# L1 attention: who makes the key units of a score tile, with GpSimd as a third maker

**Trace summary.** How to read it: one execution, slowest core, us unless ns; L and a number is a source line. 1 busy time by engine, 2 the same in 40 slices (tenths; PEclk the granted TensorE clock), 3 DMA queues, 4 the chain that set the end, 5 groups by cost and what they waited for, 6 DMA issues and landing times. The chain is left out here.

```text
span 7380.2 us, 225051 instructions
## 1 busy us (share of the span) xinstructions
PE 6908.1 (94%) x90952; PEld 4768.1 (65%) x90952; DVE 5660.2 (77%) x7705; ACT 5228.4 (71%) x4511; POOL 358.3 (5%) x382
## 2 busy tenths in 40 slices
PE   8786999999999999999999999999998688999978
PEld 7785666666666666666666666666665465555565
DVE  1126999999999999999999999999996544444425
ACT  1114998999899899889989989998994223555511
POOL 0001111000000100000010000001000000000000
PEclk6557999999999999999999999999997557999968
DMA  1101110111011011101101101110110000000010
GB/s 40 34 14 34 37 41 28 33 41 37 27 38 41 25 36 42 32 30 42 38 25 37 42 25 36 41 36 27 41 39 6 3 0 3 13 13 6 13 62 7
DMA packets 113223, 214.65 MB, mean 29 GB/s; under 512 B 21041, under 2 KB 37068, under 8 KB 112015
## 3 DMA queue, kind: packets, MB, share of 16 engines
q1 hardware_dynamic: 111962, 191.59, 8.7%
q0 software_dynamic: 320, 9.44, 0.6%
HBM read 174.91 MB, written 21.36 MB: 27 GB/s over the span
## 5 line engine op out<-in xcount | busy, mean ns | idle before, releaser
L1324 PE MATMUL l_score<-l_unit,l_sel 128*32 128x288 f32 x67584 | 4297.8, 408 | 62.6 <-DVE l_unit L1040 38.3
L1171 ACT ACTIVATE l_unit<-l_q,l_xdup 128x2304 f32<-128x2304 f32 x1920 | 4118.6, 2209 | 115.7 <-PE l_score L1324 79.4
L1324 PEld LDWEIGHTS l_score<-l_unit,l_sel 128*32 128x32 f32 x67584 | 2802.3, 109 | 1409.9 <-issue 336.0
L1040 DVE TENSOR_SCALAR l_unit<-l_q,l_xdup 128x2304 f32<-128x2304 f32 x2304 | 3229.6, 1409 | 65.6 <-PE l_score L1324 63.4
L1082 DVE SCALAR_TENSOR_TENSOR l_wide_acc<-l_row,l_minus_k,l_wide_acc 128x576 f32<-128x576 f32 x1512 | 1217.1, 808 | 0.0
L1905 DVE TENSOR_REDUCE mq_mx<-mq_wide 128x1 f32<-128x576 f32 (+1 forms) x320 | 241.9, 756 | 349.5 <-PE mq_wide L1973 349.1
L1947 ACT COPY mq_pt<-mq_turned 128x512 f32<-128x512 f32 (+1 forms) x320 | 173.9, 543 | 317.5 <-PE mq_turned L1997 311.0
L904 POOL TENSOR_TENSOR l_vbs<-l_vb,l_bvb 128x64 f32<-128x64 f32 x288 | 213.5, 742 | 3648.6 <-PE l_score L1348 3510.1
L1195 ACT ACTIVATE l_e<-l_e,l_vb 128x576 f32<-128x576 f32 x288 | 223.0, 774 | 181.1 <-DVE l_e L1093 163.6
L1203 ACT COPY l_at<-l_turn 128x512 f32<-128x512 f32 x288 | 166.8, 579 | 155.7 <-PE l_score L1348 134.6
L1953 ACT ACTIVATE mq_p<-mq_wide,mq_nmx 128x576 f32<-128x576 f32 (+1 forms) x320 | 237.9, 743 | 39.5 <-DVE mq_nmx L1907 39.5
(11 more groups left out here) (350 smaller groups left out, 5154.7 us busy)
## 6 DMA issues: line engine op xcount, KB each, us to landing
l_row<-q_scratch SPq DMA_DIRECT2D x512, 288.0 KB
q_scratch<-l_signed_q SPq DMA_DIRECT2D x72, 144.0 KB, 4.1
fno_w_modes<-in_f_modes POOLq DMA_DIRECT2D x4, 2304.0 KB, 15.1
mo_cr<-ctx_scratch SPq DMA_DIRECT2D x8, 1152.0 KB, 5.4
ctx_scratch<-mq_c_out SPq DMA_DIRECT2D x16, 512.0 KB, 3.3
fno_lhs<-fno_spec SPq DMA_DIRECT2D x64, 72.0 KB, 2.0
ctx_scratch<-mq_c_out SPq DMA_DIRECT2D x8, 128.0 KB, 3.2
out_dram<-res SPq DMA_DIRECT2D x4, 256.0 KB, 3.7
```

Source lines behind the costliest of these rows:

```text
L1040: nc.vector.tensor_scalar(unit[:, (KEYS * p + g) % RING, :, :].rearrange("p a t -> p (a t)"), q[:].rearrange("p a t -> p (a t)"), xdup[:, ...
L1171: nc.scalar.activation(unit[:, (KEYS * p + g) % RING, :, :].rearrange("p a t -> p (a t)"), q[:].rearrange("p a t -> p (a t)"), ACT.Relu, b ...
L1324: last = mm(score[32 * j:32 * j + 32, 2 * (p % 3) + half, 0:288], sel[:, j, 15 - g:47 - g], unit[:, (KEYS * p + g) % RING, j, 288 * half:2 ...
```

**Starting point.**

| what | before |
|---|---|
| median of 3 | 7368.54 us (7339.82 to 7386.39) |
| profiled execution | 7381.92 us, its span 7380.2 us |
| TensorE matmul busy | 6908.1 us, 94% |
| VectorE busy | 5660.2 us, 77% |
| ScalarE busy | 5228.4 us, 71% |
| GpSimd busy | 358.3 us, 5% |
| GpSimd, one memset of 2304 elements a partition | 2.0 us |
| unit matmuls (L1324) | 67584 records, mean 408 ns |

**Reference program.**

```python
k = x[:, :, None, :] * wk[None, None]
# scores [b, s, t, h] = -sum_w |q[b,s,h,w] - k[b,t,h,w]| / sqrt(w)
a = _l1_scores(q, k)
a = jnp.concatenate([a, jnp.zeros((b, 1, t, h), a.dtype)], axis=1)
a = jax.nn.softmax(a, axis=1)[:, :t]
bf = jnp.einsum('bsdh,bshw->bdhw', a, vf)
bb = jnp.einsum('bdsh,bshw->bdhw', a, vb)
o = (bf + bb).sum(axis=2).reshape(b, t, d)
```

**Change tried.** A table of letters now says who makes which unit. In the 30 phases from 1 to 30 of each sequence the unit of key 3 goes from ScalarE (a) to GpSimd (p); VectorE's units (v) and the phases 0, 31 and 32 stay as they were. GpSimd counts its units in a semaphore of its own, waits for the ring slot like the others, and issues the unit at key 3, ahead of its staging work at key 5. TensorE waits for the maker's semaphore.

```diff
-    def by_vector(p):
+    def makers(p):
         if p in (0, 31, 32):
-            return [g not in (2, 5, 8, 11, 14) for g in range(KEYS)]
+            return "vvavvavvavvavvav"
         if p % 2:
-            return [g % 2 == 0 for g in range(KEYS)]
-        return [g not in (1, 3, 5, 8, 10, 12, 14) for g in range(KEYS)]
+            return "vavpvavavavavava"
+        return "vavpvavvavavavav"
...
+            def unit_of(b, p, g):
+                if p == 1:
+                    wait_apart(pool, (s_w, NW), s_q, 2 * b + 2)
+                wait_apart(pool, (s_w, NW), s_use, KEYS * PHASES * b + (KEYS * p + g + 1 - RING))
+                nc.gpsimd.tensor_scalar(unit[:, (KEYS * p + g) % RING, :, :].rearrange("p a t -> p (a t)"), q[:].rearrange("p a t -> p (a t)"),
+                                        xdup[:, KEYS * p + g:KEYS * p + g + 1], 0.0, ALU.add, ALU.max).then_inc(s_up, 1)
+
             def batch(b, first):
                 for p in range(PHASES):
+                    made = makers(p)
                     for g in range(KEYS):
+                        if made[g] == "p":
+                            unit_of(b, p, g)
...
                 if not first:
                     v.wait_ge(s_ua, units["a"][-1] * b)
                     v.wait_ge(s_uv, units["v"][-1] * b)
+                    v.wait_ge(s_up, units["p"][-1] * b)
...
-                        if mine[g]:
-                            vs += 1
-                            wait_apart(pe, (s_w, NW), s_uv, units["v"][-1] * b + vs)
-                        else:
-                            us += 1
-                            wait_apart(pe, (s_w, NW), s_ua, units["a"][-1] * b + us)
+                        who = made[g]
+                        sums[who] += 1
+                        wait_apart(pe, (s_w, NW), {"v": s_uv, "a": s_ua, "p": s_up}[who], units[who][-1] * b + sums[who])
```

More of the change, by code:

```diff
@@ L724, in l1_stage @@
     assert len(order) == TILES
-    def by_vector(p):
+    def makers(p):
         if p in (0, 31, 32):
-            return [g not in (2, 5, 8, 11, 14) for g in range(KEYS)]
+            return "vvavvavvavvavvav"
         if p % 2:
-            return [g % 2 == 0 for g in range(KEYS)]
-        return [g not in (1, 3, 5, 8, 10, 12, 14) for g in range(KEYS)]
-    units = {"v": [0], "a": [0]}
+            return "vavpvavavavavava"
+        return "vavpvavvavavavav"
+    units = {"v": [0], "a": [0], "p": [0]}
     for p in range(PHASES):
-        n = sum(by_vector(p))
-        units["v"].append(units["v"][-1] + n)
-        units["a"].append(units["a"][-1] + KEYS - n)
+        for who in units:
+            units[who].append(units[who][-1] + makers(p).count(who))
     steps = [0] * (PHASES + 1)
@@ L806, in l1_stage @@
         s_vbs = sem("backward_values_staged")
-        s_uv = sem("units_v"); s_ua = sem("units_a"); s_use = sem("units_summed"); s_sub = sem("score_ready"); s_e = sem("exp")
+        s_uv = sem("units_v"); s_ua = sem("units_a"); s_up = sem("units_p"); s_use = sem("units_summed"); s_sub = sem("score_ready"); s_e = sem("exp")
         s_z1 = sem("z1"); s_rz = sem("rz"); s_p = sem("probs"); s_t = sem("turned"); s_ata = sem("at_a"); s_atv = sem("at_v")
@@ L1033, in batch @@
                 for p in range(PHASES):
-                    mine = by_vector(p)
+                    made = makers(p)
                     at_keys = step_keys(p)
                     for g in range(KEYS):
-                        if mine[g]:
+                        if made[g] == "v":
                             if not (first and p == 0 and g < RING):
@@ L1164, in batch @@
                 for p in range(PHASES):
-                    mine = by_vector(p)
-                    us = units["a"][p]
+                    made = makers(p)
                     for g in range(KEYS):
-                        if not mine[g]:
+                        if made[g] == "a":
                             if not (first and p == 0 and g < RING):
@@ L1309, in batch @@
                     banks_free(b, p, first)
-                    mine = by_vector(p)
-                    vs, us = units["v"][p], units["a"][p]
+                    made = makers(p)
+                    sums = {who: units[who][p] for who in units}
                     for g in range(KEYS):
```

**Estimate beforehand.** The prediction took TensorE, ScalarE and VectorE as almost always busy, and summed VectorE's 17.8 us with GpSimd's 3.5 us: 21.3 us a phase, 2.5 us more over 240 phases, 7369 + 600, about 7970 us. Range 7560 to 8450 us.

**Outcome.** New time over old: 1.288, so slower.

The changed kernel takes 9486.41 us in the median (9462.77 to 9511.01) against 7365.22 us (7339.82 to 7386.39): ratio 1.288, 95% interval 1.283 to 1.294. The 2121 us more are 8.8 us for each of the 240 phases in which GpSimd makes a unit. The forecast of 7970 us had the direction, but not the size; 9486 lies outside its range. Ratios are worked out from the single executions (of 26 later ones of the kernel before, one of 11231 us at a granted clock of 0.68 is left out), so they differ a little from the quotient of two medians.

A forecast was written before the change was run, and what follows sets the result against it.

The forecast's parts named there:

- GpSimd is shut out while VectorE runs its fast unit instructions, and the two engines' work adds up: L1 stage, SBUF access: GpSimd's unit makes little headway until VectorE stops; 17.8 + 3.5 = 21.3 us a phase, before 18.8.
- GpSimd's own work, 3.5 us, with 5.2 us as an upper bound: GpSimd's 2304-element unit, undisturbed: estimated 3.5 us, between a memset's 2.0 us and 5.2 us at 2.3 ns an element.
- the forecast's own sum: VectorE's 17.8 us plus GpSimd's 3.5 us a phase: 2.5 us more over 240 phases, 7369 + 600, about 7970 us.
- Until the ring is full and VectorE stops: L1 stage: GpSimd's unit makes little headway until VectorE stops at a full ring; no separate size given.
- The lead of 5.5 us: L1 stage: TensorE needs GpSimd's unit about five units, some 5.5 us, after its ring slot comes free.
- Nothing comes back from ScalarE: ScalarE is spared 2.2 us a phase but waits for ring slots too, so nothing is given back.
- The forecast's strongest rival: GpSimd done within 5.5 us, VectorE not slowed, ScalarE's slack removing stalls: at most 0.3 us a phase, 7300 us; faster 0.12.

**Why the prediction was wrong.**

The main cause of the 2121 us: GpSimd needs 8.0 us of its own for one unit and, in most phases, another 4.1 us to be let into SBUF by VectorE. TensorE runs out of other units 4.7 us after GpSimd's slot comes free, so it stands still for 7.5 us in such a phase, 1682 us over the kernel, and then runs at half clock for some 4 us. During GpSimd's 8.0 us VectorE, which was 95% busy, is held for 7.2 us in the mean.

How the times close, from spans and the groups of unit matmuls (loss against the span of before, 7380.2 us; longer matmuls against 4297.8 us busy; held is VectorE's units against 3229.6 us busy and its row steps against 1217.1 us; a spare operation is one that GpSimd writes to an idle buffer while ScalarE makes the unit):

| kernel | loss, us | TensorE's wait for GpSimd's unit | longer matmuls | VectorE held |
|---|---|---|---|---|
| the change | 2081 | 1682 | 478 | 1726 |
| unit of key 5 in place of 3 | 1804 | 1329 | 457 | 1710 |
| unit in four instructions | 2797 | 2270 | 591 | 45 |
| a quarter of the unit | 670 | 563 | 177 | 23 |
| spare whole unit, 88 phases, no waiter | 634 | 0 | 158 | 637 |
| spare quarter, 88 phases, no waiter | -12 | 0 | 0 | 11 |

Wait and longer matmuls together give the loss within 11% wherever TensorE waits for the unit. Where nobody waits for GpSimd, VectorE's 637 us of being held are the loss of 634 us. So there are two paths of nearly equal length, and they do not add up: the late unit (8.7 us a phase by the spans) and the held VectorE (7.2 us a phase in the run that had only that). They lie in the same microseconds: in one phase of the changed kernel's trace TensorE stood still from 3522.56 to 3530.11 us and VectorE's held unit lasted from 3522.64 to 3531.17 us. That the longer path sets the time is my reading of this. Either alone makes the kernel slower by a fifth or more: the spare unit's 7.2 us in all 240 phases would be some 1730 us, an estimate from 88 phases, and four short instructions that hardly hold VectorE, though their unit is later still (14.3 us), cost 2797 us.

Point by point:

- **"GpSimd is shut out while VectorE runs its fast unit instructions, and the two engines' work adds up": right.** With the work done for nobody, the phase grew by 7.2 us; 17.8 us of VectorE's work and 8.0 us of GpSimd's, less the 18.8 us of before, are 7.0.
- **GpSimd's own work, 3.5 us, with 5.2 us as an upper bound: the step that failed.** It is 8.0 us (fastest of 240: 8.04 us; 7.98 us from VectorE's subtract to the end), 3.5 ns an element. The bound was the slope of a two-input operation between 64 and 192 elements, 2.3 ns, from two single records (taken on from these, 0.29 us and 2240 further elements at 2.34 ns, it is 5.5 us and not 5.2). The unit's `tensor_scalar` has one input but two operations, and it was dearer by the element than that operation, not cheaper. With 8.0 us in its place the forecast's own sum is 7369 + 240 x 7.0 = 9050 us, most of the way to 9486.
- **"Until the ring is full and VectorE stops": wrong in when.** GpSimd was let in earlier, in 201 of 240 phases at VectorE's subtract of key 5, which reads PSUM, and then held VectorE. Moving GpSimd's unit from key 3 to key 5 cut its record from 12.07 to 10.13 us (medians) and left its end at 7.98 us behind the subtract.
- **The lead of 5.5 us, and no term for TensorE's own path: mis-sized and left out.** The forecast had TensorE need the unit 5.5 us after its slot comes free, and it used this lead in no sum. The lead is 4.7 us: TensorE uses the five other units in 1.01 us each, and GpSimd starts 0.4 us after its slot was used. The sum took only VectorE's path; TensorE's is longer: 12.07 us less the lead is 7.4 us of wait (7.5 in the trace), and 64 matmuls after it took 6.06 us, 1.9 us more than the 4.14 us at full clock. That is 9.4 us in this one phase. In the mean of all 240 the wait is 7.0 us and the longer matmuls are 2.0 us, against 8.7 us by the spans.
- **Nothing comes back from ScalarE: right.** With the unit of key 3 made by nobody and awaited by nobody the kernel took 7373.98 us, ratio 0.9997 (0.9983 to 1.001). The forecast's strongest rival, 7300 us with ScalarE's slack removing stalls, had nothing to stand on even with a GpSimd that costs nothing.

The Trainium skill, GPSIMD Engine Reference, section 4.1 "Engine selection", puts one-input elementwise work on GpSimd at roughly line rate. Here 2304 elements took 8.0 us undisturbed, against 1.41 us of VectorE and 2.21 us of ScalarE for the same operation; the measurement decides.

What stays open: why an operation of 576 elements leaves VectorE nearly alone and one of 2304 holds it; and why GpSimd, mostly kept out by a unit and a row step back to back, got in between them in 23 of 240 phases. The traces show both, not the reason. Nor was a late unit of just 12 us tried without the hold; the run in four instructions had 14.3 us.

**What to carry to other kernels.**

An idle engine is no free engine. Before work goes to GpSimd, look at what VectorE does meanwhile: where it is nearly full of SBUF-to-SBUF instructions, the time of a long GpSimd instruction has to be added to VectorE's (a spare one of 2304 elements cost 7.2 us each time, one of 576 elements nothing: 7381 against 7373 us), and GpSimd's wait to be let in has to be added to the latency of what it makes. Take the price of an operation from a record of the same operation and size, not from the slope of another; and count both paths, the consumer's lead against the producer's latency, and the shared resource's sum. Relief for ScalarE, whose units waited for ring slots, was worth nothing here.

**What the runs showed of the hardware.**

- One-input `tensor_scalar` with add and max, f32, on GpSimd: 8.0 us for 2304 elements a partition, 2.2 us at the fastest for 576, so 3.4 ns for each further element.
- A GpSimd instruction's record includes its wait for VectorE: a 576-element operation took from 2.2 to 8.7 us, and 6.7 us in the median where each phase had one.
- A run of VectorE instructions back to back (units and row steps, which read SBUF alone) kept a waiting GpSimd out for 4 us. In 201 of 240 phases it got in at a subtract that reads PSUM, in 16 at a gap or a copy from PSUM, and in 23 between a unit and a row step.
- With 576 elements on GpSimd no VectorE unit took over 1.9 us (three runs); with 2304, in each of the 240 phases one VectorE instruction was held, 225 times a unit that took 7.8 to 9.2 us and 15 times a row step that took 6.6 to 7.9 us.
- TensorE's granted clock was at the 1.2 GHz level for some 4 us after 7.5 us without a matmul. After waits of 3.48 us in one run it was 1.00 in one phase (64 matmuls in 4.14 us) and 0.62 in another (5.82 us).
